# Graph attention in two layers: row endings moved from GpSimd to VectorE, and a reordered second layer

## The diff under test

In layer 1 VectorE does three operations a tile in place of GpSimd's four: the minimum and a fused maximum-and-residual right behind the epilogue, and the final sum after it has split the next tile's words. In layer 2 the narrow programs change: ScalarE's later supers stand inside its narrow branch, its wait for the finished values moves to a later group, TensorE tests for narrow first, and the last super's banks are finished row by row by ScalarE and VectorE together.

```diff
@@ -253,6 +253,9 @@
         group_used = sem("group_used")
         row_done = sem("row_done")
         low_read = sem("low_read")
+        last_low = sem("last_low")
+        last_high = sem("last_high")
+        last_total = sem("last_total")
         opening_ready = sem("opening_ready")
         bank_read = sem("bank_read")
         mean_read = sem("mean_read")
@@ -316,7 +319,7 @@
 
                 def rows(k):
                     if not (isinstance(k, int) and k == 0):
-                        sp.wait_ge(elu_step, 2 * k)
+                        sp.wait_ge(elu_step, k)
                     sp.nop(nofuse=True)
                     sp.dma_start(x_in[:], x[bass.ds(k * P, P), :]).then_inc(x_in_loaded, 16)
                     sp.wait_ge(out_ready, k + 1)
@@ -390,39 +393,16 @@
             load_adj(1, 1)
             load_adj(2, 0)
 
-            def rows(k):
-                pool.wait_ge(epi, EPI_STEPS * (k + 1))
-                pool.nop(nofuse=True)
-                nc.gpsimd.tensor_scalar(e_mid[:, 1, :], e_mid[:, 0, :], 0.0, None, ALU.min).then_inc(neg_ready, 1)
-                nc.gpsimd.tensor_scalar(e_mid[:, 3, :], e_mid[:, 0, :], 0.0, -1.0, ALU.max, ALU.add
-                                        ).then_inc(elu_step, 1)
-                pool.wait_ge(elu_step, 2 * k + 1)
-                pool.wait_ge(x_in_loaded, 16 * (k + 1))
-                pool.nop(nofuse=True)
-                nc.gpsimd.tensor_tensor(e_mid[:, 3, :], e_mid[:, 3, :], x_in[:], ALU.add).then_inc(elu_step, 1)
-                pool.wait_ge(elu_step, 2 * k + 2)
-                pool.wait_ge(exp_ready, k + 1)
-                if not (isinstance(k, int) and k == 0):
-                    pool.wait_ge(out_stored, 16 * k)
-                pool.nop(nofuse=True)
-                nc.gpsimd.tensor_tensor(x_out[:], e_mid[:, 3, :], e_mid[:, 2, :], ALU.add).then_inc(out_ready, 1)
-
             load_adj(3, 1)
-            rows(0)
             with pool.Fori(0, (TILES - 4) // 2) as j:
                 load_adj(2 * j + 4, 0)
-                rows(2 * j + 1)
                 load_adj(2 * j + 5, 1)
-                rows(2 * j + 2)
             pool.wait_ge(chunk_packed, CHUNKS * (TILES - 1))
             x1_blocks = x1.rearrange("(b p) f -> p b f", p=P)
             for h in range(LAST):
                 b0, b1 = NORM_PARTS[h]
                 pool.wait_ge(out_stored, 16 * b1)
                 pool.dma_start(scratch[1][0][:, b0:b1, :], x1_blocks[:, b0:b1, :]).then_inc(x_loaded[h], 16)
-            for k in range(TILES - 3, TILES):
-                rows(k)
-
 
         @block.scalar
         def _(act):
@@ -487,7 +467,7 @@
                         cut(3 * v + 2, steep_wide[:, here, 1, 0:F], part_scratch[:, 0], 1.0)
                         cut(3 * v + 3, shallow_values[:, here, 0, 0:F], part_scratch[:, 1], 1.0 / LO)
 
-                    def group_signs(S, g):
+                    def group_signs(S, g, narrow=True):
                         if opens(S) and g < 2:
                             pass
                         elif opens(S) and g < 6:
@@ -495,9 +475,11 @@
                         else:
                             act.wait_ge(group_used, SWEEP * S + g - 3)
                         if opens(S) and g == 6:
+                            act.wait_ge(part_scaled, (2 if narrow else 3) * VALUE_PARTS)
+                            act.wait_ge(mean_summed, 2)
+                        if isinstance(S, int) and S == 1 and g == 1:
                             act.wait_ge(values_ready[0], 2 * VALUE_PARTS)
                             act.wait_ge(values_ready[1], 2 * VALUE_PARTS)
-                            act.wait_ge(mean_summed, 2)
                         act.nop(nofuse=True)
                         slab = shallow_slab(S, g).bitcast(I8)
                         for b in range(GB - 1 if by_vector(S, g) else GB):
@@ -519,7 +501,7 @@
                         act.wait_ge(thr_rows_ready, 2)
                         act.wait_ge(thr_loaded[0], 32)
                         for g in range(SWEEP):
-                            group_signs(0, g)
+                            group_signs(0, g, narrow)
                             if narrow and g in (1, 3, 5):
                                 cuts_narrow((g + 1) // 2)
                         for c in range(1, CHUNKS):
@@ -527,16 +509,33 @@
 
                     act.wait_ge(flag_ready, 2)
                     is_narrow = act.value_load(flag[0:1, 1:2])
+                    def later_supers():
+                        for S in range(1, SUPERS):
+                            for g in range(SWEEP):
+                                group_signs(S, g)
+                                if g == 6:
+                                    ends_of(S - 1)
+
+                    def last_rows():
+                        act.wait_ge(ends_ready, SUPERS - 1)
+                        for r in range(ROWS):
+                            if r < ROWS - 1:
+                                act.wait_ge(row_done, (ROWS - 1) * (SUPERS - 1) + r + 1)
+                            else:
+                                act.wait_ge(group_used, SWEEP * SUPERS)
+                            src = banks[r][:, 0:2 * PARTS * C1].rearrange("p (w t c) -> p w t c", w=2, t=PARTS)
+                            nc.scalar.activation(ends[:, r], src[:, :, 1, :], ACT.Copy, scale=1.0 / LO
+                                                 ).then_inc(last_low, 1)
+
                     with act.If(is_narrow == 1):
                         first_super(True)
+                        later_supers()
+                        last_rows()
+                        ends_of(SUPERS - 1)
                     with act.Else():
                         first_super(False)
-                    for S in range(1, SUPERS):
-                        for g in range(SWEEP):
-                            group_signs(S, g)
-                            if g == 6:
-                                ends_of(S - 1)
-                    ends_of(SUPERS - 1)
+                        later_supers()
+                        ends_of(SUPERS - 1)
                     continue
 
                 def signs(k, c):
@@ -823,10 +822,10 @@
 
                     pe.wait_ge(flag_ready, 2)
                     is_narrow = pe.value_load(flag[0:1, 1:2])
-                    with pe.If(is_narrow == 0):
+                    with pe.If(is_narrow == 1):
+                        run(True)
+                    with pe.Else():
                         run(False)
-                    with pe.Else():
-                        run(True)
                     continue
 
                 def pack_chunk(k, c, side):
@@ -1206,6 +1205,30 @@
                             to, of = ends[:, r, 1, :], banks[r][:, low:low + C1]
                         nc.vector.tensor_tensor(to, to, of, ALU.add).then_inc(bank_read, 1)
 
+                    def last_banks():
+                        S = SUPERS - 1
+
+                        def first_half(r):
+                            src = banks[r][:, 0:2 * PARTS * C1].rearrange("p (w t c) -> p w t c", w=2, t=PARTS)
+                            dve.wait_ge(last_low, r + 1)
+                            nc.vector.tensor_tensor(ends[:, r], ends[:, r], src[:, :, 0, :], ALU.add
+                                                    ).then_inc(bank_read, 1)
+
+                        def second_half(r):
+                            k = S * ROWS + r
+                            dve.wait_ge(bank_read, ROWS * S + r + 1)
+                            nc.vector.tensor_scalar(ends[:, r, 1, :], ends[:, r, 1, :], scale_c[:, k:k + 1], None,
+                                                    ALU.mult).then_inc(last_high, 1)
+                            dve.wait_ge(last_high, r + 1)
+                            nc.vector.scalar_tensor_tensor(ends[:, r, 0, :], ends[:, r, 0, :], scale_a[:, k:k + 1],
+                                                           ends[:, r, 1, :], ALU.mult, ALU.add
+                                                           ).then_inc(last_total, 1)
+
+                        for r in range(ROWS):
+                            first_half(r)
+                            second_half(r)
+                        dve.wait_ge(last_total, ROWS)
+
                     def read_banks(S, narrow):
                         read_low(S, 0, narrow)
                         for r in range(ROWS):
@@ -1214,8 +1237,8 @@
                             read_high(S, r, narrow)
                         dve.wait_ge(bank_read, ROWS * S + ROWS)
 
-                    def finish_rows(S, stage):
-                        at = [(0, 3, 7, 9, 10)[stage]]
+                    def finish_rows(S, stage, skipped=0):
+                        at = [(0, 3, 7, 9, 10)[stage] - skipped]
 
                         def then(ins):
                             at[0] += 1
@@ -1334,9 +1357,12 @@
                         else:
                             with dve.Fori(1, SUPERS) as S:
                                 one_super(S)
```

(26 more changed lines are left out.)

## The program it belongs to

```python
def layer(x, adj, W, a, slope):              # x: 8192 x 64 f32, adj: 8192 x 8192 int32 (0 or 1)
    h = jnp.maximum(_layernorm(x), 0.0) @ W
    e = jax.nn.leaky_relu((h @ a[:64])  + (h @ a[64:]).T, slope)
    e = jnp.where(adj > 0, e, very_negative)
    return x + jax.nn.elu(jax.nn.softmax(e, axis=1) @ h)
x = layer(x, adj, L0_gnn_W, L0_gnn_a, 0.2)
x = layer(x, adj, L1_gnn_W, L1_gnn_a, 0.01)
```

## The kernel as it stood

| what | value |
|---|---|
| timed, median of 3 | 1372.5 us |
| profiled execution: time, span | 1363.61 us, 1361.9 us |
| TensorE, VectorE, ScalarE, GpSimd busy, whole span | 93%, 88%, 85%, 30% |
| layer 1, 400 to 600 us: the same four, us of 200 | 199.64, 178.53, 176.42, 118.61 |
| layer 2, 1000 to 1200 us: TensorE, VectorE, ScalarE, us of 200 | 188.95, 191.32, 198.61 |
| idle of VectorE ahead of the mean of layer 2 (L1293), waiting for TensorE (L757) | 5.6 us, once |

### Profiler output for the unedited kernel

How to read it: one execution, slowest core, us unless ns; L and a number is a source line. 1 busy time by engine, 2 the same in 40 slices (tenths; PEclk the granted TensorE clock), 3 DMA queues, 4 the chain that set the end, 5 groups by cost and what they waited for, 6 DMA issues and landing times. The chain is left out here.

```text
span 1361.9 us, 64690 instructions
## 1 busy us (share of the span) xinstructions
PE 1264.0 (93%) x25186; PEld 1242.3 (91%) x25186; DVE 1202.3 (88%) x3453; ACT 1162.9 (85%) x1288; POOL 412.6 (30%) x775
## 2 busy tenths in 40 slices
PE   8599999999999999999999868799999999898986
PEld 7599999999999999999999757799898989898986
DVE  3988988888888888888888779799999999999997
ACT  4688888888888888888887378899999999999990
POOL 2146656556555555655555000000000000000000
PEclk9699999999999999999999879899999999999999
DMA  8679999999999999999999030000000000000001
GB/s 192 188 131 199 202 192 204 207 201 191 209 200 200 203 200 203 200 200 198 203 203 191 15 126 2 9 2 18 2 18 2 18 2 18 2 18 2 18 2 26
DMA packets 114998, 157.23 MB, mean 115 GB/s; under 512 B 45952, under 2 KB 46336, under 8 KB 114880
## 3 DMA queue, kind: packets, MB, share of 16 engines
q0 software_dynamic: 74224, 136.09, 55.2%
q1 hardware_dynamic: 40080, 17.38, 5.0%
q10 hardware_dynamic: 576, 2.10, 0.4%
HBM read 285.48 MB, written 4.26 MB: 213 GB/s over the span
## 5 line engine op out<-in xcount | busy, mean ns | idle before, releaser
L550 ACT ACTIVATE sign<-thresholds,s_row 128x2048 bf16<-128x2048 f32 x256 | 512.2, 2001 | 38.6 <-PE pack L843 37.7
L384 POOL DMA_DIRECT2D adj_in<-in_adj x512 | 290.3, 570 | 152.4 <-PE pack L843 90.2
L857 PE MATMUL acc_steep<-steep_values,work 128*128 128x130 f16 x4096 | 281.9, 220 | 6.7 <-DVE work L1449 5.0
L857 PE MATMUL acc_shallow<-shallow_values,work 128*128 128x130 f16 x4096 | 281.2, 220 | 1.5 <-issue 1.5
L843 PE MATMUL pack<-powers,adj_in 128*128 128x8 bf16 x4096 | 265.2, 166 | 11.3 <-issue 8.0
L843 PE MATMUL pack<-powers,sign 128*128 128x8 bf16 x4096 | 264.6, 166 | 0.3 <-issue 0.3
L843 PEld LDWEIGHTS pack<-powers,adj_in 128*128 128x128 bf16 x4096 | 246.4, 96 | 10.8 <-issue 10.7
L857 PEld LDWEIGHTS acc_steep<-steep_values,work 128*128 128x128 fp8e4 x4096 | 241.5, 97 | 9.0 <-issue 6.1
L504 ACT ACTIVATE adj_in<-thresholds,s_row 128x1024 int8<-128x1024 f32 x234 | 245.0, 1135 | 1.9 <-PE turn L785 1.9
L857 PEld LDWEIGHTS acc_shallow<-shallow_values,work 128*128 128x128 fp8e4 x4096 | 242.0, 98 | 1.7 <-issue 1.6
L504 ACT ACTIVATE work<-thresholds,s_row 128x1024 int8<-128x1024 f32 x226 | 237.1, 1135 | 7.0 <-issue 4.1
(11 more groups left out here) (262 smaller groups left out, 2013.5 us busy)
## 6 DMA issues: line engine op xcount, KB each, us to landing
adj_in<-in_adj POOLq DMA_DIRECT2D x512, 256.0 KB, 7.4
thresholds<-threshold SPq DMA_DIRECT2D x16, 512.0 KB, 7.5
packed_adj<-in_x_turned ACTq DMA_DIRECT2D x4, 512.0 KB, 5.9
x_in<-in_x SPq DMA_DIRECT2D x64, 32.0 KB, 5.2
x_after_layer<-x_out SPq DMA_DIRECT2D x64, 32.0 KB, 4.1
sign<-x_after_layer SPq DMA_DIRECT2D x8, 256.0 KB, 2.9
out_x<-sign SPq DMA_DIRECT2D x8, 256.0 KB, 2.7
adj_in<-x_after_layer POOLq DMA_DIRECT2D x2, 512.0 KB, 7.7
```

The lines of the kernel that those rows point to most:

```text
L384: pool.dma_start(adj_in[:, slot, :], adj[rows_of_k, c * CHUNK:(c + 1) * CHUNK]).then_inc(adj_loaded[slot], 16)
L550: nc.scalar.activation(sign[:, slot:slot + 2, :].rearrange("p a b -> p (a b)"), thresholds[:, c * CHUNK:(c + 2) * CHUNK], ACT.Sign, bias=s ...
L857: mm = pe.matmul(acc[w][:, 0:values.shape[2] * C1], work[:, w, b, :], values[:, b, :, :].rearrange("p t c -> p (t c)"), start=(b == 0), st ...
```

## Timing with the edit

About level: a run takes 0.38% less time than it did.

| | before | after |
|---|---|---|
| timed, median (22 runs each) | 1371.14 us | 1364.47 us |
| ratio | | 0.9962, 95% interval 0.9948 to 0.9977 |
| span of the profiled execution | 1361.9 us | 1363.2 us |

A forecast was written before the change was run, and what follows sets the result against it. TensorE was taken to bound layer 1 and ScalarE layer 2. Gains of 3.5 + 4.1 + 1.3, about 9 us, less 1 us for layer 1, made 8 us: 1364.5 us, range 1357 to 1373.

The forecast's parts named there:

- TensorE's order of programs: Start of layer 2: testing narrow first removes most of TensorE's 7.8 us in issue, some 3.5 us of it on ScalarE's path.
- ScalarE's 4.1 us: Layer 2: ScalarE's 4.1 us in issue where its narrow branch ends goes once the shared sweeps stand inside the branch.
- The start as a sum: Start of layer 2: 3.5 us from TensorE's order plus 4.1 us from ScalarE's idle time, 7.6 us together.
- The end: Last bank's read to first operation on the denominators: 2.95 us on VectorE falls to about 1.6, 1.3 us less.
- Layer 1: VectorE's three added operations, 0.5 us a tile, fit its 0.27 and 0.25 us waits for TensorE; at most 2 us lost.
- a little: Layer 1: some help for VectorE from GpSimd's four operations no longer running beside its masks; no size in us given.
- The total: Whole kernel: 8 us gained, 1364.5 us, range 1357 to 1373; chance 0.70 of being faster by over 0.3%.

## Looking back

### Why the prediction came near, and which of its steps failed

**The main cause.** The gain is made at the start of layer 2 and, for a smaller part, at its end. With the changes of layer 2 alone, GpSimd still finishing the rows of layer 1, the kernel took 0.9932 of the time before (0.9906 to 0.9958); with VectorE finishing those rows and layer 2 as before it took 1.0015 (0.9993 to 1.0037). ScalarE paces layer 2 (busy 198.39 of 200 us from 1000 to 1200 us in the changed kernel), and from its first sign to the first sign of group 6 (counted from 0) the changed kernel took 58.56 us where it took 64.71 before; the four kernels with neither of the two parts that act there (TensorE testing for narrow first, and ScalarE's wait for the values moved) took 64.71 to 66.14. At the end, from the first read of the last bank to the denominators, it took 1.24 us in place of 2.95.

**TensorE's order of programs: held.** The prediction took TensorE's 7.8 us of idle time ahead of the mean's products for the cost of reaching the branch that is not tested first, and put 3.5 us of it on ScalarE's path. With that order alone changed, the idle time was 1.7 us, the stretch to group 6 took 62.41 us, which is 2.3 us less than before and 3.0 less than the mean of 65.45 us of four kernels that change neither this order nor ScalarE's wait, so a little under the 3.5, and the kernel took 0.9972 of the time (0.9954 to 0.9990). Within the long idle time, in all five traces that have it, one packet of 0.02 MB moved on a queue that the profile calls an instruction queue; in the three traces with narrow first none did in the 9 us up to the first product. The profile does not say which engine the packet was for. In the kernel before, loads of the thresholds kept the DMA engines 86% busy over those 7.8 us; whether they lengthened them no run shows. The Trainium skill, in "Runtime: NRT & Kernel Launch", section "Instruction fetch mechanics", says that a taken branch to code outside the fetched window has to wait for a fetch of it. TensorE's 7.8 us against 1.7, and that packet, agree with it.

**ScalarE's 4.1 us: the step that failed.** The prediction put them down to the place "where its narrow branch ends and the shared sweeps begin", and expected them to go because the sweeps move into the branch. Both are wrong. The idle time stands ahead of group 6 of the first super, in the middle of the branch, and is ScalarE's wait for VectorE to finish the values: VectorE's last such operation ended at 865.01 us (863.79 + 1.22) and ScalarE went on at 865.17. The two rows, before:

```profile
863.79 1.22 DVE L1119 SCALAR_TENSOR_TENSOR shallow_values<-shallow_values,adj_in 128x1024 f16<-128x1024 f16 x1
```

```profile
865.17 16.74 ACT L504 ACTIVATE work<-thresholds,s_row 128x1024 int8<-128x1024 f32 x16 [4.14 <-issue]
```

The profile named no releaser and called it issue. With the sweeps put into the branch and the wait left where it was, 4.48 us of idle time stayed; with the wait alone moved to a later group it was gone, and the stretch took 60.91 us, 4.5 less than the mean of 65.45. The forecast of the time survived only because the diff moved that wait too.

**The start as a sum.** The prediction added 3.5 us for TensorE's order and 4.1 for ScalarE's idle time, 7.6. Both parts together gave 6.15 us between the changed kernel and the one before, and 6.9 us with the changes of layer 2 alone (57.79); against the mean of 65.45 these are 6.9 and 7.7. The parts add up nearly whole (3.0 and 4.5), though ScalarE now waits 2.87 us for TensorE in the middle of it.

**The end: held, a little small.** The gain from the last bank's read to the denominators was put at 1.3 us and measured 1.7 in three traces.

**Layer 1: the amount held as far as the runs can tell, the reason did not.** The prediction took 0.5 us a tile for VectorE's three added operations and let two waits for TensorE, 0.27 and 0.25 us, pay for them, with at most 2 us lost. The waits were not used: over 110 to 740 us they are 16.1 and 12.3 us after, 17.3 and 12.4 before. What paid for them was VectorE's idle time ahead of its masks (`adj_in<-adj_in`), 11.4 us before and none after. VectorE's busy time grew by only 4.4 us there (567.96 against 563.58), since the operations beside the added ones got shorter, as the groups of this stretch show (count, then busy us and mean ns, then idle time before them). Before:

```profile
L968 DVE TENSOR_SCALAR adj_in<-adj_in 128x1024 bf16<-128x1024 bf16 x465 | 179.9, 434 | 11.4 <-DMA adj_in<-in_adj 3.2
L1449 DVE TENSOR_SCALAR work<-steep_words 128x512 uint16<-128x512 uint16 x472 | 110.2, 302 | 0.0
L1449 DVE TENSOR_SCALAR work<-shallow_words 128x512 uint16<-128x512 uint16 x464 | 104.9, 296 | 17.3 <-PE acc_shallow L857 17.3
```

After:

```profile
L967 DVE TENSOR_SCALAR adj_in<-adj_in 128x1024 bf16<-128x1024 bf16 x465 | 171.6, 420 | 0.0
L1475 DVE TENSOR_SCALAR work<-shallow_words 128x512 uint16<-128x512 uint16 x472 | 101.0, 289 | 16.3 <-PE acc_shallow L856 16.1
L1475 DVE TENSOR_SCALAR work<-steep_words 128x512 uint16<-128x512 uint16 x464 | 101.0, 288 | 0.0
...
L1508 DVE SCALAR_TENSOR_TENSOR e_mid<-e_mid,x_in 128x64 f32<-128x64 f32 x58 | 13.1, 226 | 8.0 <-DMA x_in<-in_x 7.8
L1517 DVE SCALAR_TENSOR_TENSOR x_out<-e_mid 128x64 f32<-128x64 f32 x58 | 12.7, 218 | 0.0
L1505 DVE TENSOR_SCALAR e_mid<-e_mid 128x64 f32<-128x64 f32 x58 | 11.4, 196 | 2.0
```

The prediction had named this help, as "a little". It was over half of what the operations cost: the three lasted 37.2 us together, and with GpSimd's four operations gone the masks and the two unpackings took 21.4 us less, the masks falling from 434 to 420 ns each and the unpacking of the steep words from 302 to 288. The Trainium skill, in "SBUF — State Buffer", section "SBUF: two separate sides", says that GpSimd and a VectorE operation in a two-port mode, or with two inputs in SBUF, contend for one pair of ports, which the one that starts first holds for its whole instruction. The shorter masks agree with it; no run here separates the ports from other causes.

What layer 1 did get is a new wait, for a load. The prediction did not ask when the row's input arrives. SyncE issues it behind the store of the row before, and with VectorE finishing the rows and layer 2 as before, VectorE, whose next operations stand behind it, waited for it in 15 tiles, 7.9 us in all. With the input loaded a tile earlier into a second buffer the wait was gone, and 59 tiles took 636.59 us in place of 638.50, a difference about as large as the 1.8 us between single traces of kernels with GpSimd's rows. From tile 2's shallow sums to the first sign of layer 2 the kernels with one buffer and VectorE's rows took 698.03 and 698.15 us, those with GpSimd's rows 696.77 to 699.05: the last tiles gave back about what the input cost, with 20.3 us from tile 61's sums to tile 63's against 22.5 to 23.6.

**The total.** The prediction's 1364.5 us met the median of 1364.47, and that close a hit is luck: it was counted from 1372.5 us, 1.4 above the median of the kernel before over 22 runs (1371.14), and its gain of 8 us was 6.7 by the medians and 5.2 by the ratio (3.2 to 7.1). From tile 2's shallow sums to the end of the span, behind the part that differs from trace to trace, it took 1258.21 us before, 1252.98 with the whole change and 1252.67 with the changes of layer 2 alone: 5.2 and 5.5 less, so a gain of about 5 us is seen in the traces too. The ratio of layer 2's changes alone, 0.9932, is of 6 executions, and its interval (0.9906 to 0.9958) overlaps that of the whole change (0.9948 to 0.9977). That the whole change gains less than layer 2's part alone is therefore not shown; layer 1's part, at 1.0015 (0.9993 to 1.0037), may cost up to 5 us or nothing. Against the one trace of the kernel before, the 6.9 us won up to group 6 with layer 2's changes alone stand beside 2.3 us lost between tile 2's sums and the first sign (699.05 against 696.77), a stretch that these changes do not touch; so much do single traces differ, and no sum of their stretches is surer than that.

### What to carry to other kernels

Idle time that the profile calls issue has no known releaser, and it may be a wait: before a mechanism is put under it, look for the last operation of another engine that ended just ahead of it, and read in the code what the engine waits for at that instruction. Where an engine chooses between two long programs, test for the likely one first: here that took TensorE's idle time from 7.8 to 1.7 us. When work is moved from a spare engine to a busy one, ask of each of its inputs when it arrives, not only what the operations cost.

### What was not expected of the hardware

Three operations more in each of some 58 tiles added only 4.4 us to VectorE's busy time in that stretch, as the masks beside them fell by 14 ns each and the unpackings by 7 to 14 when GpSimd stopped computing. GpSimd's own load instructions went the other way, from 564 to 638 ns each, while their loads landed in 5.8 us in place of 7.4 (medians of the page). Of one instruction queue a packet moved inside TensorE's 7.8 to 8.2 us of idle time in five traces of five, and none in the three where that time was 1.7 us. And the first 110 us of two traces can differ by 7 us: tile 2's sums came between 103.69 and 110.81 us in eight kernels whose program up to there differs only in how rows are loaded and finished, or not at all.
